# A Mamba-2 stage rearranged: output kept with channels on partitions, decays from row broadcasts

**Trace summary.** The page is one execution under the profiler, slowest core; times in us unless marked ns, Lnnn a source line. Parts: engine busy times, 40 slices in busy tenths (PEclk is TensorE's granted clock), DMA queues, the critical chain, the costliest instruction groups (busy, mean ns, idle before and its releaser), DMA issues. The chain is left out here.

```text
span 4230.6 us, 52314 instructions
## 1 busy us (share of the span) xinstructions
PE 3576.9 (85%) x16233; PEld 2102.1 (50%) x16233; DVE 2297.0 (54%) x4341; ACT 1884.1 (45%) x3482; POOL 1164.4 (28%) x3098
## 2 busy tenths in 40 slices
PE   4789989989999899899899898775688878888768
PEld 3345445444445455455445454343466666666643
DVE  3345545455455455455455455236777777777631
ACT  1233233233233333333333332115888888888711
POOL 0022022022022022022022021002766666666500
PEclk8899999999999999999999999887677777777789
DMA  0100100100100100100100000010000000000000
GB/s 30 73 20 1 62 5 1 66 1 1 66 1 19 47 1 21 46 1 21 45 1 23 18 1 1 10 36 1 1 1 2 1 1 1 1 1 1 1 31 28
DMA packets 18794, 72.64 MB, mean 17 GB/s; under 512 B 4528, under 2 KB 10160, under 8 KB 15408
## 3 DMA queue, kind: packets, MB, share of 16 engines
q1 hardware_dynamic: 18480, 68.84, 4.4%
HBM read 64.64 MB, written 4.19 MB: 16 GB/s over the span
## 5 line engine op out<-in xcount | busy, mean ns | idle before, releaser
L1315 ACT ACTIVATE X<-ah_z,ah_trial 128x256 bf16<-128x256 f32 (+6 forms) x896 | 732.3, 823 | 25.1 <-POOL ah_trial L1418 14.0
L583 POOL TENSOR_TENSOR m_rhs_seg<-m_da,masks 128x512 f32<-128x512 f32 x256 | 264.0, 1042 | 763.3 <-PE m_ps_a L511 703.0
L549 PE MATMUL m_ps_d<-m_w_out,m_yT 128*128 128x512 f32 x1024 | 462.1, 594 | 7.0 <-DVE m_yT L728 7.0
L500 PE MATMUL m_ps_a<-m_w_gate,hT 128*128 128x512 f32 x1024 | 467.2, 600 | 0.0
L1270 PE MATMUL ah_ps_o<-a_v,X 128*128 128x17 f32 x2304 | 354.9, 282 | 44.8 <-DVE hT L1515 44.8
L511 PE MATMUL m_ps_a<-m_rhs_seg,masks 128*128 128x512 f32 x512 | 287.5, 644 | 121.1 <-ACT m_mix L636 60.6
L1270 PEld LDWEIGHTS ah_ps_o<-a_v,X 128*128 128x128 f32 x2304 | 339.7, 221 | 52.0 <-ACT X L1326 48.1
L653 ACT ACTIVATE m_squares<-m_y 128x512 bf16<-128x512 f32 x128 | 80.6, 630 | 607.2 <-DVE m_y L711 607.2
L500 PEld LDWEIGHTS m_ps_a<-m_w_gate,hT 128*128 128x128 f32 x1024 | 197.8, 193 | 251.3 <-issue 251.3
L701 DVE TENSOR_TENSOR m_y<-m_ps_c,m_decay_in 128x512 f32<-128x512 f32 x112 | 77.5, 692 | 444.1 <-PE m_ps_c L524 444.1
L549 PEld LDWEIGHTS m_ps_d<-m_w_out,m_yT 128*128 128x128 f32 x1024 | 192.9, 190 | 242.1 <-issue 233.2
(11 more groups left out here) (221 smaller groups left out, 6894.0 us busy)
## 6 DMA issues: line engine op xcount, KB each, us to landing
m_w_xbc<-in_w_xbc SPq DMA_DIRECT2D x8, 2560.0 KB, 9.1
m_w_gate<-in_w_gate SPq DMA_DIRECT2D x8, 2048.0 KB, 7.4
m_w_out<-in_w_out SPq DMA_DIRECT2D x8, 2048.0 KB, 8.4
X<-in_x SPq DMA_DIRECT2D x1, 2048.0 KB, 8.3
x_away<-X SPq DMA_DIRECT2D x1, 2048.0 KB, 10.3
X<-x_away SPq DMA_DIRECT2D x1, 2048.0 KB, 9.0
out<-X SPq DMA_DIRECT2D x1, 2048.0 KB, 7.0
mlp_bits<-in_k SPq DMA_DIRECT2D x6, 256.0 KB, 3.4
```

Source lines behind the costliest of these rows:

```text
L500: last = pe.matmul(ps_gate, hT[:, k, c * P:(c + 1) * P], w_gate[:, k, half * BANK:(half + 1) * BANK], start=(k == 0), stop=(k == KT - 1))
L549: last = pe.matmul(ps_out, yT[:, i, :], w_out[:, half * 4 + i, :], start=(half == 0 and i == 0), stop=(half == 1 and i == 3))
L583: pool.tensor_tensor(rhs_seg[:, q], A.da[:, c, g, h0:h0 + 4].unsqueeze(2).to_broadcast([P, 4, P]), env.upto[:].unsqueeze(1).to_broadcast([ ...
L1315: act.activation(sign[:, at % 2, 0:(t + 1) * P], z[:, h % RING, cols(t)], ACT.Sign, bias=trial[:, h % RING, 0, t - 1:t], scale=-1.0, accum ...
```

**Starting point.**

- time, median of three: 4234.62 us
- the profiled execution: own time, span: 4232.43 us, 4230.6 us
- busy over the span: TensorE matmul, VectorE, ScalarE, GpSimd: 3576.9, 2297.0, 1884.1, 1164.4 us
- stretch 1000 to 1400 us (Mamba groups): the same four: 369.17, 200.77, 131.42, 70.94 of 400 us
- granted TensorE clock in that stretch: 0.99 of full speed
- requests of w_out for a group, at the end of the group before: 1075.4 us (one of them), 2325.2 us (the last)
- first VectorE work of the stage behind: 2636.4 us
- start of two consecutive units, late in the last group (VectorE L701): 2563.28 and 2576.83 us
- ScalarE table loads in 1000 to 1800 us: 38 before the Exp (L636), 38 before the Silu (L643), 1283 ns each
- diagonal products, 128x64 (L524), 1000 to 1800 us: 623 matmul instructions, 73.8 us
- output product of one unit (L549) in the timeline: 8 matmul instructions in 3.65 us

**Computes.**

```python
dA = jnp.swapaxes(dtc, 2, 3) * A[None, None, :, None]
cs = jnp.cumsum(dA, axis=-1)
seg = cs[..., :, None] - cs[..., None, :]
Lmat = jnp.where(tri, jnp.exp(seg), 0.0)
xdt = xc * dtc[..., None]
scores = jnp.einsum('bclhn,bcshn->bchls', Cc, Bc) * Lmat
Ydiag = jnp.einsum('bchls,bcshp->bclhp', scores, xdt)
decay_states = jnp.exp(cs[..., -1:] - cs)
states = jnp.einsum('bclhn,bchl,bclhp->bchpn', Bc, decay_states, xdt)
chunk_decay = jnp.exp(cs[..., -1])
...                    # prev: states carried from chunk to chunk, new = carry * cd + st
Yoff = jnp.einsum('bclhn,bchpn,bchl->bclhp', Cc, prev, jnp.exp(cs))
Y = (Ydiag + Yoff).reshape(Bsz, S, H, P) + x * D[None, None, :, None]
...
yg = y * jax.nn.silu(gate)
yg_g = yg.reshape(Bsz, S, NG, GROUP)
rstd = jax.lax.rsqrt(jnp.mean(jnp.square(yg_g), axis=-1, keepdims=True) + EPS)
out = (yg_g * rstd).reshape(Bsz, S, INTER) * norm_w
return out @ out_proj_w.T
```

**Change tried.** The stage is rewritten. The separate function for dt is folded into it, overlapped with the first projections. The diagonal and the carried-state product are computed with channels on partitions: in the diagonal product xdt becomes the stationary operand, held in a 128-wide tile whose other half is zero, so that two heads accumulate into one 128x128 output, and the channel order of the weights is permuted on the host to suit. The four transposes of y and its scaling by norm_w go; w_out is scaled once for each group on ScalarE. The decay matrix is made without TensorE: the running sums cs are transposed once, written to DRAM, and in each unit a row of 8x128 values is broadcast to all partitions by DMA, followed by eight Relu with a bias and one Exp on ScalarE. A second broadcast (exp of cs) scales the carried-state part. The gate is made with channels on partitions for two chunks at a time, 256 tokens per matmul. Squares are added on GpSimd and summed across partitions by two one-column matmuls for each chunk. D comes in as a per-partition scalar. Loads of the next group's weights are requested earlier, from ScalarE's queue, and the hardware loops over the groups are unrolled. The core of the diff:

```diff
-                def decays(u, q):
-                    n = 2 * u + q
-                    pe.wait_ge(rhs_done, g * 2 * NU + n + 1 + ONE)
-                    if n >= 1:
-                        pe.wait_ge(exp_done, g * 2 * NU + n + ONE)
-                    pe.matmul(ps_seg, env.after[:], rhs_seg[:, q].rearrange("p h l -> p (h l)"),
-                              start=True, stop=True).then_inc(seg_done, 1)
...
-                def turn_y(u):
-                    pe.wait_ge(y_done, g * NU + u + 1 + ONE)
-                    if u >= 1:
-                        pe.wait_ge(yT_done, g * NU + u + ONE)
-                    for i in range(4):
-                        last = pe.transpose(ps_yT[:, i * P:(i + 1) * P], y[:, u % 2, i * P:(i + 1) * P], env.ident[:])
-                    last.then_inc(yT_turned, 1)
...
+            for g in range(NG):
+                for u in range(NU):
+                    c, half = u // 2, u % 2
+                    U = g * UG + u
+                    row = (g * 2 + half) * NT + c
+                    if U >= 2:
+                        sp.wait_ge(y_prod, U - 1)
+                    sp.dma_start(mix[:, u % 2], env.cs_rows[row].partition_broadcast(P)).then_inc(mix_in[u % 2], 16)
+                    if c:
+                        if U >= 2:
+                            sp.wait_ge(y_step, read_at(U - 1))
+                        for x in range(2):
+                            sp.dma_start(fade[x * HD:(x + 1) * HD, u % 2],
+                                         env.fade_rows[row, x * BANK:(x + 1) * BANK].partition_broadcast(HD)).then_inc(
+                                             fade_in[u % 2], 16)
...
+            def gates(g, q):
+                if q < 4:
+                    out = ps_c[:, q % 2]
+                    if q == 0:
+                        pe.wait_ge(gate_w_in, g * 16 + 16)
+                        pe.wait_ge(b_done, g + 1)
+                    elif q >= 2:
+                        pe.wait_ge(gate_done, g * GATES + q - 1)
+                else:
+                    out = ps_gate
+                    pe.wait_ge(gate_done, g * GATES + q)
+                    if q == 4:
+                        pe.wait_ge(conv_done, g * CT + CT - 1)
+                p = q // 4
+                for n in range(2):
+                    j = 2 * (q % 4) + n
+                    for k in range(KT):
+                        last = pe.matmul(out[:, n * HALF:(n + 1) * HALF], w_gate[:, k, j * P:(j + 1) * P],
+                                         hT[:, k, p * HALF:(p + 1) * HALF], start=(k == 0), stop=(k == KT - 1))
+                last.then_inc(gate_prod, 1)
...
+            def products(g, u):
+                c, half = u // 2, u % 2
+                U = g * UG + u
+                if u == 0:
+                    pe.wait_ge(gate_done, g * GATES + 4)
+                else:
+                    pe.wait_ge(y_step, read_at(U))
+                if c:
+                    pe.wait_ge(state_done, state_at(g, u - 2))
+                    for i in range(4):
+                        last = pe.matmul(ps_off[:, i * P:(i + 1) * P], state[:, half, i * P:(i + 1) * P],
+                                         xbc[:, XT + 1, c * P:(c + 1) * P], start=True, stop=True)
+                    last.then_inc(off_done, 1)
+                pe.wait_ge(mix_done, U + 1)
+                pe.wait_ge(x_read, U + 1)
+                for i in range(4):
+                    for x in range(2):
+                        last = pe.matmul(ps_diag[:, i * P:(i + 1) * P], xdt[:, u % 2, i, x, :], mix[:, u % 2, 4 * x + i, :],
+                                         start=x == 0, stop=x == 1)
+                last.then_inc(y_prod, 1)
+                if c < NT - 1:
+                    pe.wait_ge(dec_done, state_at(g, u))
+                    if u:
+                        pe.wait_ge(state_done, state_at(g, u) - 1)
+                    else:
+                        pe.wait_ge(cb_done, g + 1)
+                    pe.matmul(ps_state, b_tok[:, c, :], xdec[:], start=True, stop=True).then_inc(state_prod, 1)
+            def square_total(g, c):
+                pe.wait_ge(sq_summed, g * UG + 2 * c + 2)
+                if c:
+                    pe.wait_ge(ms_done, g * NT + c)
+                else:
+                    pe.wait_ge(conv_done, g * CT + CT)
+                for half in range(2):
+                    last = pe.matmul(ps_ssq, square_sum[:, half, :], env.ones[:, 0:1], start=half == 0, stop=half == 1)
+                last.then_inc(ssq_prod, 1)
...
+                turn_x(g, 0)
+                for q in range(4):
+                    if q == 0 and g == 0:
+                        pe.wait_ge(rows_out, 16 * 4 * NG)
+                    gates(g, q)
                 for u in range(NU):
...
+                    U = g * UG + u
+                    if 0 < c < NT - 1:
+                        pool.wait_ge(off_done, off_at(g, u))
+                        pool.wait_ge(state_done, state_at(g, u - 2))
+                        pool.tensor_tensor(by_two(state[:, half]), by_two(state[:, half]), by_pair(decay_chunk, c, g, half),
+                                           ALU.mult).then_inc(state_faded, 1)
+                    if u + 1 < NU:
+                        decayed(u + 1)
+                    pool.wait_ge(sq_done, U + 1)
+                    if U:
+                        pool.wait_ge(sq_summed, U)
+                    pool.tensor_tensor(square_two[:], squares[:, 0:2], squares[:, 2:4], ALU.add).then_inc(sq_step, 1)
+                    pool.wait_ge(sq_step, U + 1)
+                    if U >= 2:
+                        pool.wait_ge(ssq_prod, U // 2)
+                    pool.tensor_tensor(square_sum[:, half], square_two[:, 0], square_two[:, 1], ALU.add).then_inc(sq_summed, 1)
+                    if u and half == 0:
+                        pool.wait_ge(ms_done, g * NT + c)
+                        pool.wait_ge(added, g * NT)
+                        pool.tensor_tensor(rstd[:, c - 1:c], ms[:, c - 1:c], env.minus_half[:, 0:1], ALU.pow).then_inc(rstd_done, 1)
...
+            def decays(g, u):
+                c, half = u // 2, u % 2
+                U = g * UG + u
+                act.wait_ge(mix_in[u % 2], 16 * (U // 2 + 1))
+                h0 = g * HG + half * HU
+                for h in range(HU):
+                    act.activation(mix[:, u % 2, h, :], mix[:, u % 2, h, :], ACT.Relu, bias=cs[:, c, h0 + h:h0 + h + 1],
+                                   scale=-1.0).then_inc(lag_done, 1)
+                act.wait_ge(lag_done, HU * (U + 1))
+                act.activation(mix[:, u % 2], mix[:, u % 2], ACT.Exp, scale=-1.0).then_inc(exp_done, 1)
...
+            def inputs(g, u):
+                c, half = u // 2, u % 2
+                U = g * UG + u
+                dve.wait_ge(x_turned, U + 1)
+                if U >= 2:
+                    dve.wait_ge(y_prod, U - 1)
+                    dve.wait_ge(dec_done, g * LATE + min(u - 1, LATE))
+                dve.tensor_tensor(padded(u % 2), by_two(ps_xT), by_pair(dt, c, g, half), ALU.mult).then_inc(x_read, 1)
+                dve.wait_ge(exp_done, U + 1)
+                dve.tensor_tensor(mix[:, u % 2], mix[:, u % 2], cb[:, c, :].unsqueeze(1).to_broadcast([P, HU, P]),
+                                  ALU.mult).then_inc(mix_done, 1)
+            def outputs(g, u):
+                c, half = u // 2, u % 2
+                U = g * UG + u
+                at = step_at(g, u)
+                y_u = y[:, u % 2]
+                if U >= 2:
+                    dve.wait_ge(out_prod, U - 1)
+                    dve.wait_ge(sq_done, U - 1)
+                dve.wait_ge(y_prod, U + 1)
+                if c:
+                    dve.wait_ge(off_done, off_at(g, u))
+                    dve.wait_ge(fade_in[u % 2], 32 * (g * (LATE // 2) + u // 2))
+                    if u > 2 or g:
+                        dve.wait_ge(y_done, U)
+                    dve.tensor_tensor(faded[:], ps_off.rearrange("p (i l) -> p i l", i=4), fade[:, u % 2],
+                                      ALU.mult).then_inc(y_step, 1)
+                    at += 1
+                for i in range(4):
+                    op = dve.scalar_tensor_tensor(out=y_u[:, i, :], in0=xbc[:, half * 4 + i, c * P:(c + 1) * P],
+                                                  scalar=d_col[:, g, half * 4 + i:half * 4 + i + 1],
+                                                  in1=ps_diag[:, i * P:(i + 1) * P], op0=ALU.mult, op1=ALU.add)
+                    op.then_inc(y_step, 1)
+                dve.wait_ge(y_step, at + 4)
+                if c:
+                    dve.tensor_tensor(faded[:], faded[:], y_u, ALU.add).then_inc(y_summed, 1)
+                    dve.wait_ge(y_summed, off_at(g, u))
+                dve.wait_ge(gate_done, g * GATES + 4 * (c // 2) + 4)
+                dve.tensor_tensor(y_u, faded[:] if c else y_u,
+                                  gate[:, (c // 2) % 2, half * 4:half * 4 + 4, (c % 2) * P:(c % 2 + 1) * P],
```

(194 more changed lines are left out.)

463 lines of the change are left out of this document (172 added, 291 removed).

**Outcome.** New time over old: 0.892, so faster.

The changed kernel takes 3775.41 us (median of four, 3773.95 to 3779.57) against 4233.44 us before in the same comparison. The ratio is 0.892, with a 95% interval of 0.890 to 0.894. The spans fell by 4230.6 - 3772.2 = 458.4 us.

A forecast was written before the change was run, and what follows sets the result against it. TensorE sets the pace in the Mamba stage, busy 369 of 400 us. Gains 350+110+50+18+20-30, about 520 us, less some 70 for new waits, gave 3780 us, range 3690 to 3910.

The forecast's parts named there:

- Decay matmuls: TensorE's path in the Mamba stage: removing them and their two waits saves about 350 of 409 us busy and idle time.
- Transposes of y and the new sums of squares: TensorE: 1024 transposes go, about 154 us busy; 110 us counted, after overlapping fill and about 20 us of one-column sums.
- Gate: TensorE's 256-column gate products: twice the instructions at half the length, 30 us allowed as a cost.
- Diagonal products: TensorE: doubling columns to 128 costs nothing, 0.121 us each against 0.118 for 64 columns.
- The waits for B and for weights, and the dt step: TensorE waits: most of B's 55.7 us and w_xbc's 18.6 go; 15 to 30 us of dt hide behind first projections.
- It stays off the path: Broadcast, Relu, Exp, mask and diagonal product: some 15 us for two units, where TensorE needs 9 to 12 for each.
- the slow broadcasts: DMA broadcasts reading one row: a unit takes 17 us instead of 14, 380 us more, about 4500 us; slower 0.04.
- 70 us for new waits: Some 70 us taken off the summed gain of about 520 us for new waits, no place named.

**Why the prediction was right, and where single steps missed.**

**The main cause.** TensorE paces the Mamba loop in both kernels, and the change takes its decay matmuls, and their waits, out of TensorE's order. Leaving just these matmuls out of the old kernel (the Exp then reading the masked copies directly) took it from 4232.08 to 3843.58 us: 388.5 of the 458 us. Leaving out the transposes of y as well gave 3785.63 us, 446.5 us less. Everything else in the rewrite adds about 12 us net, a balance of larger terms, chiefly the earlier start (42 us) and the waits gone ahead of B's and x's transposes (79 us), against new waits and what they bring (about 92 us) and the sums of squares (32 us).

**Decay matmuls: right in mechanism, sized low.** The prediction counted 350 us for these matmuls and their waits; they were worth 388.5. Putting equal work back without waits took the kernel to 4065.45 us, so 222 us were work (256 matmuls of 0.87 us) and 164 us waiting, though the trace shows only 121 us as waits. The rest stands on both sides of each wait: the end of the instruction ahead, 0.16 us, is no longer overlapped, and the decay matmul behind takes 0.93 us where it takes 0.86 without a wait. For 176 waits that makes some 40 us, an estimate.

**Transposes of y and the new sums of squares: sized wrongly.** The prediction counted 1024 transposes, 154 us busy, and took 110 us net of the new sums. The trace has 512 of them, one instruction each, 76.8 us busy and 0.43 us for a set of four. Their value was 58 us once the decay matmuls were gone, less 32 us of busy time for the one-column products: 26 us. With the decay matmuls in place they were worth nothing, because they stood in the wait of the second decay matmul for the Exp on the first: from the first to the second it is 1.80 us with and without them. Leaving them out alone made the old kernel 22 us slower (4254.21 us). TensorE waited 52 us longer, was busy only 32 us less, and spent 145 us in place of 98 at the lower clock level. The prediction treated the two gains as independent; they are not.

**Gate: an allowance that was not needed.** 30 us were set aside for twice the instructions of half the length. The 256-column gate products take 352.9 + 111.8 = 464.7 us of busy time, the 512-column ones took 467.2.

**Diagonal products: right in the main.** The prediction said that 128 columns cost no more than 64. They take 0.122 us each against 0.118, 249.6 us of busy time against 242.4.

**The waits for B and for weights, and the dt step: right.** The prediction took 50 us for B's transposes, 18 for the wait for w_xbc and 20 for dt. The 55.7 us wait ahead of B's transposes is gone, and the first projection starts 42.2 us earlier, which holds the 18.6 us wait for w_xbc and the dt step's. A wait of 23.3 us ahead of each group's first transposes of x (the total of eight) went too, which the prediction had not counted.

**"It stays off the path": wrong in part.** The prediction said that the new chain of broadcast, Relu, Exp and mask product would not hold up TensorE. The broadcasts are as quick as estimated (512 KB land in 3.7 us, 3 to 6 foreseen), so the slow broadcasts that the prediction named as the way to a slower kernel did not come. But VectorE's add into X, which frees the output bank, stands behind the mask product, which waits for the Exp, and the Relus ahead of it stand behind the squares of an earlier unit in ScalarE's order. TensorE waits 49.4 us for that add and 13.5 us for the gate's bank. When 278 us of work was put into TensorE's order, only 185 us showed and those waits nearly vanished, so the new gaps and the lower clock that they bring cost about 92 us. With one Relu in place of eight the kernel took 3735.84 us, 39.6 less. The prediction's 70 us for new waits, set aside without naming a place, covered most of this.

**Why the total came so close** (3780 against 3775). The terms' errors cancel, and that is luck. Counted too low as gains: decays by 38 us, x's wait by 23, B and the start by 10, and 30 us taken off for the gate in vain. Counted too high: the transposes by 84 us, and the new waits were 22 us dearer than set aside. Of the small terms the diagonal and carried-state products are 11 us dearer, B's transposes and the state products 13 us cheaper. Some ten microseconds of the gain stay unassigned in this tally. Only the largest term, the decay matmuls with their waits, was near its measured size by its own reading.
